# Sums of the softmax weights over keys: four steps to a group, with the second pair tile added by an accumulating DMA

**Trace summary.** How to read it: one execution, slowest core, us unless ns; L and a number is a source line. 1 busy time by engine, 2 the same in 40 slices (tenths; PEclk the granted TensorE clock), 3 DMA queues, 4 the chain that set the end, 5 groups by cost and what they waited for, 6 DMA issues and landing times. The chain is left out here.

```text
span 4731.9 us, 68176 instructions
## 1 busy us (share of the span) xinstructions
PE 4630.4 (98%) x24976; PEld 2572.3 (54%) x24976; DVE 3346.7 (71%) x5663; ACT 2446.4 (52%) x4652; POOL 2820.4 (60%) x2207
## 2 busy tenths in 40 slices
PE   7999989999999999999999999999999999996999
PEld 6888844444444444444444444444444444434777
DVE  6444477777777777777777777777777777744776
ACT  2222226666666666666666666666666666661211
POOL 2111037777777777777777777777777777780000
PEclk9999979999999999999999999999999999998999
DMA  7655531112121212121212112111212121104443
GB/s 253 212 202 201 197 89 37 50 48 54 41 58 36 61 31 63 32 61 43 57 39 53 50 41 53 41 50 49 54 42 58 36 61 31 30 15 174 166 158 118
DMA packets 250862, 372.60 MB, mean 79 GB/s; under 512 B 36545, under 2 KB 103105, under 8 KB 245442
## 3 DMA queue, kind: packets, MB, share of 16 engines
q1 hardware_dynamic: 250562, 368.66, 26.2%
HBM read 211.82 MB, written 156.24 MB: 78 GB/s over the span
## 5 line engine op out<-in xcount | busy, mean ns | idle before, releaser
L699 DVE TENSOR_REDUCE part_max<-ps_m 128x1 f32<-128x512 f32 x4096 | 2547.8, 683 | 842.4 <-PE ps_m L595 840.6
L770 POOL TENSOR_TENSOR pair<-p_sb 128x512 f32<-128x512 f32 x2048 | 2565.9, 1283 | 920.6 <-ACT p_sb L687 597.0
L687 ACT ACTIVATE p_sb<-ps_s 128x512 f32<-128x512 f32 x4096 | 2114.8, 603 | 1288.4 <-PE ps_s L615 1225.2
L615 PE MATMUL ps_s<-q_st,k_st 97*128 97x512 f32 x4096 | 1728.5, 424 | 6.8 <-ACT p_sb L687 6.8
L595 PE MATMUL ps_m<-k_st,q_st 96*128 96x512 f32 x4096 | 1636.8, 403 | 21.6 <-POOL k_st L762 20.1
L615 PEld LDWEIGHTS ps_s<-q_st,k_st 97*128 97x128 f32 x4096 | 773.0, 189 | 1010.8 <-ACT p_sb L687 452.0
L629 PE MATMUL ps_o<-p_sb,v_sb 128*32 128x512 f32 x8192 | 1090.7, 605 | 0.0
L595 PEld LDWEIGHTS ps_m<-k_st,q_st 96*128 96x128 f32 x4096 | 786.2, 192 | 186.3 <-DVE part_max L699 29.2
L639 PE MATMUL ps_d<-pair,ones 128*32 128x512 f32 x4096 | 534.0, 593 | 3.8 <-POOL pair L770 3.8
L629 PEld LDWEIGHTS ps_o<-p_sb,v_sb 128*32 128x32 f32 x8192 | 161.3, 108 | 349.9 <-ACT p_sb L687 295.4
L166 POOL TENSOR_TENSOR xb<-xin,bo_row 128x2048 f32<-128x2048 f32 x16 | 75.5, 4716 | 428.1 <-DMA xin<-in_x 417.3
(11 more groups left out here) (93 smaller groups left out, 2631.9 us busy)
## 6 DMA issues: line engine op xcount, KB each, us to landing
q_st<-q_hi_d SPq DMA_DIRECT2D x128, 256.0 KB, 4.2
k_st<-k_hi_d SPq DMA_DIRECT2D x128, 256.0 KB, 4.9
xin<-in_x SPq DMA_DIRECT2D x16, 1024.0 KB, 8.4
xb_d<-xb SPq DMA_DIRECT2D x16, 1024.0 KB, 5.1
q_hi_d<-s_hi SPq DMA_DIRECT2D x64, 256.0 KB, 2.0
q_lo_d<-s_lo SPq DMA_DIRECT2D x64, 256.0 KB, 2.3
k_hi_d<-s_hi SPq DMA_DIRECT2D x64, 256.0 KB, 2.3
k_lo_d<-s_lo SPq DMA_DIRECT2D x64, 256.0 KB, 2.6
```

The source lines that it names most:

```text
L615: nc.tensor.matmul(ps_s[:, (HG * s + h) % RING_S, :], k_st[0:ROWS + 1, unit // QC % 2, kt // TT, h, kt % TT * P:(kt % TT + 1) * P], q_st[0 ...
L687: nc.scalar.activation(p_sb[:, s % SLOTS, h, :], ps_s[:, (HG * s + h) % RING_S, :], ACT.Exp, scale=SCALE).then_inc(p_ready, 1)
L699: nc.vector.tensor_reduce(part_max[:, unit % 2, col, n:n + 1], ps_m[:, seq % RING_M, :], AX.X, ALU.max).then_inc(max_taken, 1)
L770: nc.gpsimd.tensor_tensor(pair[:, m % PAIR_RING, h, :], p_sb[:, s % SLOTS, h, :], p_sb[:, (s + 1) % SLOTS, h, :], ALU.add).then_inc(paired, 1)
```

**Old kernel.**

| what | value |
|---|---|
| time, median of 3 | 4730.73 us |
| time of the profiled execution | 4733.77 us |
| its span in the trace | 4731.9 us |
| TensorE matmul busy | 4630.4 us (98%) |
| VectorE busy | 3346.7 us (71%) |
| GpSimd busy | 2820.4 us (60%) |
| ScalarE busy | 2446.4 us (52%) |
| mean share of the 16 DMA engines, 2000 to 3000 us | 0.20, at 50 GB/s |
| granted TensorE clock, 2000 to 3000 us | 1.00 |

**Reference program.**

```python
x = L0_attn_x                                   # (4, 2048, 512) f32, 16 heads of 32
# attention on the layer-normed x, q also gets ocr_bias
scores = jnp.einsum('bhsd,bhtd->bhst', q, k) / math.sqrt(HEAD_DIM)
scores = scores + _band_mask(S, scores.dtype)   # 0.1 where |i - j| <= 2
attn = jax.nn.softmax(scores, axis=-1)
out = jnp.einsum('bhst,bhtd->bhsd', attn, v)
x = x + out.transpose(0, 2, 1, 3).reshape(B, S, D_MODEL) @ Wo.T + bo
# then x + linear(quantised layernorm(x)), weights quantised too
```

**Patch.** Two pair tiles now make a group of four steps. GpSimd writes a pair tile of all four heads with one instruction of 128 x 2048 elements in place of four of 128 x 512. After the odd macro of a group it waits for its own addition and issues a DMA from SBUF to SBUF that adds the odd pair tile onto the even one (1 MB). `add_keys` then runs once in four steps, on the even tile, and waits for the DMA's semaphore. It comes nine steps after the group's first step (`SUM_LAG`), so the last sums of a unit fall at kt 5 of the next one; copying them, storing them, and loading them back for the inversion move to kt 7, 7 and 8, and the store of the reciprocals to kt 10.

```diff
--- before.py
+++ after.py
@@ -428,6 +428,8 @@
     TURN_AFTER = 8
     SLOTS = 8
     PAIRS = KT // 2
+    QUADS = PAIRS // 2
+    SUM_LAG = 9
     PAIR_RING = 4
     NDEN = HG * CH // P
 
@@ -437,6 +439,7 @@
     ones_set, max_scored, max_taken, max_row, shift_loaded = (
         sem("ones_set"), sem("max_scored"), sem("max_taken"), sem("max_row"), sem("shift_loaded"))
     scored, p_ready, banded, paired = sem("scored"), sem("p_ready"), sem("banded"), sem("paired")
+    merged = [sem(f"merged{i}") for i in range(2)]
     pv_done, sum_done, o_copied, sum_copied, o_out, sum_out = (
         sem("pv_done"), sem("sum_done"), sem("o_copied"), sem("sum_copied"), sem("o_out"), sem("sum_out"))
     den_loaded, den_inverted, rec_out, rec_loaded = (
@@ -544,11 +547,11 @@
                 for kt in range(KT):
                     s = KT * unit + kt
                     if unit > 0:
-                        if kt == 4:
+                        if kt == 7:
                             store_sum(unit - 1)
-                        if kt == 6:
+                        if kt == 8:
                             load_den(unit - 1)
-                        if kt == 9:
+                        if kt == 10:
                             store_rec(unit - 1)
                         if kt == 11:
                             load_rec(unit - 1)
@@ -630,14 +633,14 @@
                                             p_sb[:, s % SLOTS, h, :], start=(kt == 0), stop=(kt == KT - 1))
                 last.then_inc(pv_done, 1)
 
-            def add_keys(m):
-                unit, n = m // PAIRS, m % PAIRS
+            def add_keys(quad):
+                unit, n = quad // QUADS, quad % QUADS
                 if n == 0:
                     at_least(pe, sum_copied, unit)
-                pe.wait_ge(paired, HG * (m + 1))
+                pe.wait_ge(merged[quad % 2], 16 * (quad // 2 + 1))
                 for h in range(HG):
-                    last = nc.tensor.matmul(ps_d[h * HD:(h + 1) * HD, :], ones[:], pair[:, m % PAIR_RING, h, :],
-                                            start=(n == 0), stop=(n == PAIRS - 1))
+                    last = nc.tensor.matmul(ps_d[h * HD:(h + 1) * HD, :], ones[:], pair[:, 2 * quad % PAIR_RING, h, :],
+                                            start=(n == 0), stop=(n == QUADS - 1))
                 last.then_inc(sum_done, 1)
 
             pe.wait_ge(ones_set, 3)
@@ -645,15 +648,15 @@
                 maximum(0, j)
             for j in range(HG * LEAD):
                 ahead(1, j)
-            for s in range(ST + 4):
+            for s in range(ST + SUM_LAG - 3):
                 if s < ST:
                     for h in range(HG):
                         score(s, h)
                         ahead(*max_at(s, h))
                 if 2 <= s < ST + 2:
                     weigh(s - 2)
-                if s >= 4 and s % 2 == 1:
-                    add_keys(s // 2 - 2)
+                if s >= SUM_LAG and s % 4 == SUM_LAG % 4:
+                    add_keys((s - SUM_LAG) // 4)
 
         @block.scalar
         def _(act):
@@ -663,7 +666,7 @@
                 nc.scalar.activation(o_st, ps_o[:], ACT.Copy).then_inc(o_copied, 1)
 
             def copy_sum(unit):
-                act.wait_ge(sum_done, PAIRS * (unit + 1))
+                act.wait_ge(sum_done, QUADS * (unit + 1))
                 at_least(act, o_out, 32 * unit)
                 nc.scalar.activation(sum_st, ps_d[:], ACT.Copy).then_inc(sum_copied, 1)
 
@@ -675,13 +678,13 @@
                 unit, kt = s // KT, s % KT
                 if kt == 2 and unit > 0:
                     copy_o(unit - 1)
-                if kt == 4 and unit > 0:
+                if kt == 7 and unit > 0:
                     copy_sum(unit - 1)
                 if kt == 14 and unit > 0:
                     o_high(unit - 1)
                 if s >= SLOTS:
                     act.wait_ge(pv_done, s - SLOTS + 1)
-                    act.wait_ge(paired, HG * ((s - SLOTS) // 2 + 1))
+                    act.wait_ge(paired, (s - SLOTS) // 2 + 1)
                 for h in range(HG):
                     act.wait_ge(scored, HG * s + h + 1)
                     nc.scalar.activation(p_sb[:, s % SLOTS, h, :], ps_s[:, (HG * s + h) % RING_S, :], ACT.Exp,
@@ -765,10 +768,13 @@
                 pool.wait_ge(p_ready, HG * (s + 2))
                 if near(s) or near(s + 1):
                     pool.wait_ge(banded, bands_to[s + 1])
-                at_least(pool, sum_done, m - PAIR_RING + 1)
-                for h in range(HG):
-                    nc.gpsimd.tensor_tensor(pair[:, m % PAIR_RING, h, :], p_sb[:, s % SLOTS, h, :],
-                                            p_sb[:, (s + 1) % SLOTS, h, :], ALU.add).then_inc(paired, 1)
+                at_least(pool, sum_done, (m - PAIR_RING) // 2 + 1)
+                nc.gpsimd.tensor_tensor(pair[:, m % PAIR_RING], p_sb[:, s % SLOTS], p_sb[:, (s + 1) % SLOTS],
+                                        ALU.add).then_inc(paired, 1)
+                if m % 2 == 1:
+                    pool.wait_ge(paired, m + 1)
+                    pool.dma_start(pair[:, (m - 1) % PAIR_RING], pair[:, m % PAIR_RING],
+                                   accum_op=ALU.add).then_inc(merged[m // 2 % 2], 16)
                 if m % PAIRS == 5 and m > PAIRS:
                     scale_o(m // PAIRS - 1)
                 if m % PAIRS == 6 and m > PAIRS:
```

**Forecast.** TensorE was taken to bound the kernel where the change acts: 4731 us less 220 for halved key sums is 4511, and 20 us allowed for step 14 led to 4530 us, range 4500 to 4800.

**Effect.** The kernel now needs 3.2% less time.

The changed kernel takes 4579.71 us, the median of four runs (4576.01 to 4581.97), against 4730.83 us. The ratio is 0.9679 with a 95% interval of 0.9662 to 0.9695: faster by 3.2%, 151 us. The profiled execution took 4576.01 us, with a span of 4574.1 us; the one before the change has a span of 4731.9 us, so that the two traces lie 158 us apart where the medians lie 151.

The account below looks back on a forecast made before the run.

Parts of the forecast that it names:

- the prediction's 220 us: Key sums on TensorE: 256 fewer calls at 0.86 us each, 220 us, all on the path that sets the end.
- The DMA in time: Accumulating DMA in every group: estimated 10.2 us, with about 14.7 us from the odd addition's end to the key sums.
- GpSimd and step 14: ScalarE's rounding copy waits for GpSimd's scaling, an issue later: 0.3 us in each of 64 units, 20 us.
- The step that failed: VectorE: Denominator's round trip, now with only three steps: a delay there stops VectorE and then TensorE; no size given.
- The risk that did not come: New DMA beside the shift load (1.8 us) and denominator's round trip: late DMAs, range drawn out to 4800 us.
- The way to a slower kernel: Accumulation at a third of plain store's rate, 15.4 us per group against 13.96: 369 us more, 5100 us; slower 0.22.

**Why the direction was right and the size came out smaller.**

**The main cause.** TensorE bounds attention, and a call of the key sums held it for 0.86 us; the change makes 256 calls in place of 512. By the median length of each step, undisturbed by waits, a unit of 16 steps fell from 56.16 to 52.74 us, 219 us over 64 units, as the prediction's 220 us had it. With the pair addition alone written as one instruction the kernel did not move (ratio 0.9999), so the gain comes from the key sums. The measured gain is 151 us (158 us between the two traced executions), because attention gave back 58 of the 219 us: steps took 5.6 us less than the undisturbed length before the change and 52.2 us more after it.

**The DMA in time.** The prediction estimated 10.2 us for the accumulation and 14.7 us from the end of the odd addition to the key sums. It took 7.3 us from its issue, and the trace shows 14.8 us between the end of the addition (2505.52 us) and the sums (2520.35 us). This held, with more room than thought. The Trainium skill, "DMA: Bandwidth & Descriptors", section "Anatomy of one DMA — SWDGE (gpsimd) path", fits a GpSimd-issued DMA with 2.0 us plus the bytes at 436 GB/s, which would be an estimated 4.4 us here; the measured 7.3 us of this accumulating one, issue to landing, lie above it. The trace shows one cost that the prediction did not have: behind the last step TensorE waits 9.9 us for the last DMA. The stretch from the last score tile to the end is 483.2 us, against 477.7 before the change and 476.2 with the DMA left out, so that this cost is 5 to 7 us.

**GpSimd and step 14.** The prediction put the DMA's issue on GpSimd at 1 to 1.5 us and allowed 0.3 us in each of 64 units, 20 us, for ScalarE's wait in step 14. The trace shows 0.30 us of waiting and 0.88 us of issue. ScalarE's wait was there and came to 17 us: that much returned at step 14 when ScalarE's rounding copy was moved one step later, and the kernel took 4560.3 us in place of 4579.7. But the near agreement is luck. The step of every unit did not lose 0.3 us: in half of the units there was still 0.43 us of slack behind the issue and nothing was lost but in single steps, while in each third unit of four, where GpSimd's addition also waits for VectorE's band work, the step lost 0.72 us. With the band multiplications left out and the DMA in place, 0.5 us were lost at step 14 in all; with the DMA left out and the band work in place, 2.2 us.

**The step that failed: VectorE.** The prediction let VectorE stop TensorE only through a late denominator. It did not count VectorE's work in a shortened step. Twice 0.66 us of band multiplications and 2.48 us for the maxima are 3.79 us; a step without key sums is 3.06 us. Before the change every second step was 3.92 us long, and the first part of the work fell into it. Now three steps in a row are short, and where two full-width multiplications come at the start of a step behind another short one, TensorE waits for a bank of maxima: 19.8 us at steps 4, 8 and 12 of different units and 15.1 us at step 0 of every fourth unit. Another 5.8 us are lost in the same way at step 14 of every fourth unit, where the multiplications run beside GpSimd's scaling and take 2.23 us instead of 1.31. GpSimd has a part at step 0 too: with the DMA left out, its rounding remainder ran half a microsecond earlier, and the 15.1 us fell to 7.9. With the band multiplications left out, the changed kernel fell by 64 us, to 4515.9 us (58 us of attention in the traces), and the kernel before only by 6.6 us. That puts about 41 us on VectorE's stops, and the 17 us of ScalarE's wait needed the band work as well. That edit also took away GpSimd's and TensorE's waits for the multiplications, so the division into 41 and 17 us is read from the step lengths and the timelines, and only ScalarE's part has a run of its own. The 41 us are most of the 50 us between the predicted 4530 and the measured 4580.

**The risk that did not come.** The prediction drew its range out for DMAs made late by the new traffic. They did become late: the shift landed in 5.7 us instead of 1.8, the store of the reciprocals in 5.8 instead of 1.4. It cost next to nothing. With the band work left out the shift still took 5.9 us, and step 0, which waits for it, lost 0.5 us in all. The largest cost found is one store of the reciprocals that landed after 8.8 us: GpSimd's scaling came late behind it, and that unit's step 14 took 4.54 us, 1.5 us more than undisturbed. The way to a slower kernel, a DMA at 15.4 us a group, was twice as long as what was measured.

**What to carry to other kernels.**

Taking work from the bounding engine shortens only some of its steps, so compare every other engine's work with each shortened step and not with the mean: VectorE was busy 81% here between 2000 and 3000 us and still stopped TensorE in five places. When a transfer is added to an in-order engine, look for the duty behind it: the 1.2 us of wait and issue hardly load GpSimd, but ScalarE had half a microsecond of slack on the scaling that follows, and one more step of slack for the reader gave 19.5 us back. The landing of a DMA that does an addition is cheap where it has a fixed place to be hidden: here it showed once, at the end. Its issue was dearer than its landing. With the DMA left out the kernel was 38 us faster, and in the traces 27 of these came back at steps 14 and 0, behind the wait and the issue.

**What the hardware showed unexpectedly.**

A VectorE multiplication of only 8 columns took 0.16 us when GpSimd was idle and 1.79 us when it ran beside GpSimd's scaling; the row maxima, which VectorE reads from PSUM, kept their mean of 683 ns. The two rows of the multiplication in the timeline of the changed kernel, without and with GpSimd beside it:

```profile
1804.75 0.16 DVE L729 TENSOR_TENSOR p_sb<-p_sb,band_f 128x8 f32<-128x8 f32 x1
...
2534.33 1.79 DVE L729 TENSOR_TENSOR p_sb<-p_sb,band_f 128x8 f32<-128x8 f32 x1
```

The Trainium skill, "SBUF — State Buffer", section "Who interferes with whom", says that a VectorE instruction with two SBUF inputs contends with a GpSimd instruction that reads SBUF, and that a reduction on this chip never does. The trace agrees on both with the numbers above, and shows that a short instruction can last until the end of the other one.

GpSimd's scaling took 1.28 us before the change and 1.57 us in the changed kernel. That is not VectorE's doing: without the band multiplications it took as long, and with the DMA left out 1.28 us. The two rows in the timeline of the changed kernel without the band multiplications:

```profile
2502.90 0.88 POOL L766 DMA_DIRECT2D pair<-pair  x1 [0.30 <-POOL pair L762]
2503.51 1.58 POOL L750 TENSOR_TENSOR o_lo<-o_lo,o_hi 128x512 f32<-128x512 f32 x1
```

The scaling's record starts 0.27 us before the record of the DMA's issue ends. In the changed kernel this is so in 55 of the 64 scalings, which took 1.57 us in the median; the nine that started after the issue's end took 1.27 us.

An accumulating DMA of 1 MB within SBUF lands in 7.3 us in the median. With 268 MB of them in attention, two kinds of 8 KB DMAs on the other queue became late, the shift's (5.7 us instead of 1.8) and the store of the reciprocals (5.8 instead of 1.4). It did not hold for all: the load of the denominators, also 8 KB, took 1.7 us instead of 4.2, at its new place two steps later. The loads of keys and queries, 256 KB each, stayed within 0.6 us of what they had taken.
